# A residual LayerNorm after block attention: the weight loaded first, the sum kept in place, the output built in PSUM and copied out by ScalarE

## The chip, the cores and the metric

The kernel runs on one core of one Trainium2 chip. The metric is the device time in microseconds (us) of one execution: the median of the runs of a kernel. The profile shown is of one further execution, recorded by the hardware profiler. Its engines are PE (TensorE), DVE (VectorE), ACT (ScalarE), POOL (GpSimd) and SP (SyncE, which here only starts DMAs).

## What is computed

`x` is 4 x 1024 x 1024 in float32, so B = 4 batches of S = 1024 rows of H = 1024. Cut to what matters:

```python
block_repr = x.reshape(B, 8, 128, H).sum(axis=2)
keys = jnp.einsum('bnh,kh->bnk', block_repr, Wk)
keys = keys / jnp.sqrt(jnp.mean(keys * keys, -1, keepdims=True) + 1e-6) * rms_weight
attn = jax.nn.softmax(jnp.einsum('bnh,h->bn', keys, cond[1]), axis=-1)
attended = jnp.einsum('bn,bnh->bh', attn, block_repr)
y = x + (attended @ Wo.T)[:, None, :]
mu, var = mean(y, -1), mean((y - mu) ** 2, -1)
out = x + (y - mu) / jnp.sqrt(var + 1e-6) * gamma + beta
```

The projected row, called P below, is one row of 1024 numbers for each batch. It is added to all 1024 rows of the batch before the LayerNorm, and the LayerNorm's result is added to the input `x`.

## The kernel before, in words

The 4096 rows of `x` are 32 tiles of 128 rows by 1024 columns, eight tiles to a batch (tile t = 8 b + j), and all of them stay in SBUF in the tensor `X`, 16.78 MB in one piece. Each of the two weights is 4.19 MB. It is loaded into the place in `X` where batch 2 (Wk) or batch 3 (Wo) will lie later, transposed there by TensorE in 8 blocks (`w_block`, 64 transposes of 128x128 for each weight) into PSUM, and copied to `WkT` and `WoT` by ScalarE (even blocks, out of `psA`) and VectorE (odd blocks, out of `psC`). SyncE's one queue loads, in this order: batch 0, the four small vectors, Wk, Wo, batch 1, then batch 2 when Wk has been transposed and batch 3 when Wo has, and then it stores pairs of finished tiles.

For each batch b there is a "chain" that ends in P: `sums` (TensorE adds the rows of each block, with a column of ones, into `psB`), `r_copy`, `sums_t` and `rt_copy` (transposed block sums in `rT`), `keys` (times WkT), `kk_sum` and `score` (ScalarE and VectorE), `values` (times WoT), `rows`, `row_a`, `key_rms`, `row_b`, `softmax_exp`, `row_c` (a few operations on 8 numbers), `attn_col`, `col_a`, `p_rows` (P on all 128 partitions, in PSUM), `p_copy` (ScalarE, to `Pb`; the semaphore is `p_ready`), and `col_b`, `c_rows`, `rc_copy` (a row that holds P gamma + beta in pieces of bfloat16).

For each tile the kernel before does this:

- ScalarE: `rowsum` (L337), the row sums of x, well ahead of the tile.
- GpSimd: `add_p` (L279), `x2` = X + P, into one of two buffers; it waits for the square of two tiles before.
- ScalarE: `square` (L385), the sum of (x2 - mu) squared. After every fourth tile `first_rstd` (L393, L395) makes a first value of 1/sqrt(var), and GpSimd's `stats` refines it in ten small operations and writes the pieces of rstd and of -mu rstd to `SM`.
- TensorE: `stat_rows` turns these into rows, VectorE copies them to `LT` (L588), and two outer products follow for each tile: `a_tile` puts A = 1 + rstd gamma into `psA`, `c_tile` puts C = rstd (P gamma) - mu rstd gamma + beta into `psC` (both L761, two matmuls of 512 columns each).
- VectorE: `mult` (L592), X = X A, and `add` (L597), X = X + C, which is the output. SyncE stores it.

Every engine works through its own list in the order written, and waits there on semaphores. TensorE's list for a tile is `a_tile(t)`, then a piece of the chain of a later batch (a table, `START` and `TE`, says which piece stands at which of two places per tile), then `c_tile(t - 1)`. `c_tile` waits for the `add` of the tile before, as `psC` is one buffer. The chains of batches 0 and 1 are mostly ahead of the tiles.

## Time and profile before

| | us |
|---|---|
| median of 3 runs (lowest to highest) | 176.93 (176.79 to 177.15) |
| the profiled execution | 177.01 |
| its span, first to last instruction | 175.3 |
| first P ready, GpSimd's first add | 46.15 |
| last operation of VectorE starts | 170.97 |

How to read it: the profiled execution is 1.7 us longer than its span, and nothing in the span explains these 1.7 us; they are taken as fixed. The span has two parts. Up to 46 us the inputs and weights arrive and the first P is made. From then on 32 tiles are worked off, some 3.3 us each, while the chains of the later batches run between them. Matrix times depend on the clock granted to TensorE, which is shown as 1.00 for 2.4 GHz and 0.50 for 1.2 GHz.

### The profile page before, as it was taken

The numbers are of one execution on the slowest core, as the hardware profiler recorded it, in microseconds if no ns is written. First come the engines' busy times: TensorE is split into PE (matmuls) and PEld (weight loads), VectorE is DVE, ScalarE is ACT, GpSimd is POOL, SyncE is SP. The second block draws the span as 40 slices with busy tenths as digits, with TensorE's granted clock in tenths as the row PEclk, the third lists the DMA queues.
The fourth block names the chain that finished last, engine by engine and source line by source line (L and its number), as shares of the span: only waits on it lengthen the run. The fifth ranks groups of instructions, "written<-read, shape, count | busy, mean of one in ns | idle before, by whom it ended". The sixth has DMA issues, their size and how long they took to land.

```text
span 175.3 us, 3353 instructions
## 1 busy us (share of the span) xinstructions
PE 145.1 (83%) x1249; PEld 63.1 (36%) x1249; DVE 114.7 (65%) x191; ACT 101.1 (58%) x209; POOL 95.6 (55%) x134
## 2 busy tenths in 40 slices
PE   3896998998989796999999799973979588878860
PEld 1233897986335422442323442421413001111100
DVE  0340745473220466677959899989489899998972
ACT  2094864445789369999695987968081562510000
POOL 7200000000496798899896589989079989740000
PEclk9999999999699997599999789996555555555555
DMA  3999999999999970060614235516032554345556
GB/s 151 407 417 413 409 407 409 408 410 405 406 409 405 408 306 2 4 241 0 239 78 165 103 140 239 201 44 239 0 147 112 222 210 199 152 196 203 239 225 253
DMA packets 10831, 42.17 MB, mean 241 GB/s; under 512 B 552, under 2 KB 576, under 8 KB 10816
## 3 DMA queue, kind: packets, MB, share of 16 engines
q1 hardware_dynamic: 10816, 41.96, 60.0%
q8 instruction: 10, 0.16, 0.4%
q14 instruction: 5, 0.04, 0.1%
HBM read 25.18 MB, written 16.78 MB: 239 GB/s over the span
## 4 chain that ended last, share of the span: by engine, by line
POOL 30%; PE 26%; DMA 11%; ACT 10%; issue 10%; DVE 6%; SPq 4%; POOLq 0%; DVEq 0%; ACTq 0%
POOL x L279 23%; DMA X<-in_L_cond_Wo_dram 11%; PE psB L692 8%; PE psC L761 5%; DVE X L597 5%; PE psB L673 4%; ACT x L385 4%; SPq L224 3%; ACT rowjunk L337 2%; PE psA L782 2%; PE psC L782 2%; ACT Pb L371 1%; PE psA L761 1%; PE ps L749 1%; PE psA L727 1%
## 5 line engine op out<-in xcount | busy, mean ns | idle before, releaser
L279 POOL TENSOR_TENSOR x<-X,Pb 128x1024 f32<-128x1024 f32 x32 | 74.9, 2368 | 49.3 <-ACT Pb L371 49.3
L385 ACT ACTIVATE x<-x,negmu 128x1024 f32<-128x1024 f32 x32 | 36.6, 1144 | 16.3 <-POOL x L279 16.0
L597 DVE TENSOR_TENSOR X<-X,psC 128x1024 f32<-128x1024 f32 x32 | 39.0, 1218 | 8.8 <-PE psC L761 7.9
L592 DVE TENSOR_TENSOR X<-X,psA 128x1024 f32<-128x1024 f32 x32 | 38.9, 1215 | 2.6 <-PE psA L761 2.5
L337 ACT ACTIVATE rowjunk<-X 128x1024 bf16<-128x1024 f32 x32 | 33.6, 1050 | 7.5 <-DMA X<-in_x_dram 7.2
L761 PE MATMUL psC<-ROWS,LT 96*128 96x512 bf16 x64 | 27.8, 529 | 9.9 <-DVE X L597 9.9
L761 PE MATMUL psA<-ROWS,LT 96*128 96x512 bf16 x64 | 26.9, 515 | 2.4 <-DVE LT L588 0.8
L673 PE MATMUL psB<-X,ones 128*32 128x512 f32 x128 | 17.0, 646 | 1.6 <-DMA X<-in_x_dram 1.6
L692 PE MATMUL psB<-WkT,rT 128*32 128x256 f32 (+1 forms) x320 | 17.2, 352 | 0.0
L692 PE MATMUL psB<-WoT,rT 128*32 128x256 f32 (+1 forms) x320 | 16.3, 339 | 0.0
L761 PEld LDWEIGHTS psC<-ROWS,LT 96*128 96x128 bf16 x64 | 4.7, 109 | 28.3 <-issue 27.9
L761 PEld LDWEIGHTS psA<-ROWS,LT 96*128 96x128 bf16 x64 | 4.8, 107 | 21.5 <-issue 16.1
L692 PEld LDWEIGHTS psB<-WkT,rT 128*32 128x32 f32 x320 | 9.4, 112 | 5.5 <-issue 2.6
L692 PEld LDWEIGHTS psB<-WoT,rT 128*32 128x32 f32 x320 | 9.5, 109 | 4.7 <-issue 2.7
L782 PE MATMUL psA<-identF,X 128*128 128x128 f32 x64 | 8.6, 277 | 1.2 <-DMA X<-in_L_cond_Wo_dram 0.7
L793 PE MATMUL psC<-ROWS 96*128 96x512 bf16 x22 | 7.0, 483 | 2.9 <-POOL ROWS L248 2.9
L506 DVE COPY rT<-psB 128x128 f32<-128x128 f32 x8 | 1.9, 285 | 10.5 <-PE psB L683 10.5
L605 DVE COPY WoT<-psC 128x512 f32<-128x512 f32 x8 | 5.2, 686 | 4.8 <-PE psC L782 4.8
L782 PE MATMUL psC<-identF,X 128*128 128x128 f32 x64 | 8.3, 273 | 0.0
L605 DVE COPY WkT<-psC 128x512 f32<-128x512 f32 x8 | 5.2, 685 | 4.2 <-PE psC L782 4.1
L782 PEld LDWEIGHTS psA<-identF,X 128*128 128x128 f32 x64 | 6.9, 140 | 2.2 <-DMA X<-in_L_cond_Wo_dram 1.0
L782 PEld LDWEIGHTS psC<-identF,X 128*128 128x128 f32 x64 | 7.2, 140 | 0.0
(115 smaller groups left out, 143.3 us busy)
## 6 DMA issues: line engine op xcount, KB each, us to landing
X<-in_x_dram SPq DMA_DIRECT2D x8, 2048.0 KB, 23.5
out_dram<-X SPq DMA_DIRECT2D x15, 1024.0 KB, 4.0
X<-in_L_cond_Wk_dram SPq DMA_DIRECT2D x4, 1024.0 KB, 16.2
X<-in_L_cond_Wo_dram SPq DMA_DIRECT2D x4, 1024.0 KB, 20.2
out_dram<-X SPq DMA_DIRECT2D x2, 512.0 KB, 2.8
x<-in_L_cond_ln_gamma_dram SPq DMA_DIRECT2D x1, 4.0 KB
x<-in_L_cond_ln_beta_dram SPq DMA_DIRECT2D x1, 4.0 KB
x<-in_cond_dram SPq DMA_DIRECT2D x1, 4.0 KB
```

Source lines behind the costliest of these rows:

```text
L224: sp.dma_start(stage(at)[:, k0:k0 + 3:2, :], dram[:, k0:k0 + 3:2, :]).then_inc(landed[m], 16)
L279: pool.tensor_tensor(x2[:, t % 2, :], X[:, t * H:(t + 1) * H], Pb[:, (t // NT % 2) * H:(t // NT % 2 + 1) * H], ALU.add).then_inc(x2_done, 1)
L337: act.activation(rowjunk[:, :], x_tile(b, j), ACT.Copy, scale=-1.0 / H, accum_out=negx[:, bass.ds(b * NT + j, 1)]).then_inc(rowsum_done, 1)
L385: act.activation(x2[:, j % 2, :], x2[:, j % 2, :], ACT.Square, bias=negmu[:, bass.ds(b * NT + j, 1)], accum_out=sqs[:, bass.ds(b * NT + j, ...
L592: dve.tensor_tensor(x_tile(b, j), x_tile(b, j), psA[:, :], ALU.mult).then_inc(mult_done, 1)
L597: dve.tensor_tensor(x_tile(b, j), x_tile(b, j), psC[:, :], ALU.add).then_inc(final_done, 1)
L605: dve.tensor_copy(WT[:, 4 * h:4 * h + 4, k * P:(k + 1) * P], psC[:, h * HALF:(h + 1) * HALF].rearrange("p (c k) -> p c k", c=4)).then_inc( ...
L673: last = mm(psB[32 * q:32 * q + 32, 0:HALF], ones[:, 3 - i:35 - i], X[:, at:at + HALF], start=(i == 0), stop=(i == NT // 2 - 1))
L692: last = mm(psB[32 * q:32 * q + 32, at + lo:at + lo + n], rT[:, c, :], WT[:, c, k:k + n], start=(c == 0), stop=(c == HC - 1))
L761: last = mm(ps[:, f * HALF:(f + 1) * HALF], LT[:, j // G, (j % G) * P:(j % G + 1) * P], ROWS[0:K3, at + f * HALF:at + (f + 1) * HALF], sta ...
L782: last = nc.tensor.transpose(ps[:, c * P:(c + 1) * P], X[:, at:at + P], identF[:, :])
L793: mm(psC[:, 0:HALF], ROWS[0:K3, 0:P], ROWS[0:K3, 0:HALF], start=True, stop=True)
```

## The change

The sums are arranged differently, and the work is handed to other engines:

- y = x + P is made in place in `X`, so there is no `x2`: by VectorE out of PSUM for tiles 0 to 3 (`p_rows` is done a second time into `psA` for them) and by GpSimd for tiles 4 to 31. GpSimd must wait for the row sum of the raw tile, and does no `stats` any more.
- The row sums of tiles 0 to 11 are VectorE's (`reduce_sum`), those of tiles 12 to 31 ScalarE's. All 32 squares stay with ScalarE (`KIND` is "S" for every tile; the code for the other kind, `bn`, is written but never called).
- The output is (y - mu) A + (beta - P) + mu, built in a PSUM slot: `a_tile` writes A, VectorE's `mult` overwrites it with (y - mu) A (one `scalar_tensor_tensor`), `c_tile` adds three rows of beta - P to the same slot, and ScalarE's new `evacuate` adds mu and writes the result to `X`. There is no `add` on VectorE. The two slots are `psC` for even and `psA` for odd tiles; `a_tile(t)` waits for `evacuate(t - 2)`.
- `stats` is VectorE's, in eight small operations, and the copy to `LT` is ScalarE's.
- SyncE loads Wk first, then batch 0, then Wo. TensorE starts with the Wk blocks; `sums(0)` comes after them, `keys(0)` after the first two Wo blocks, in one piece, and the two halves of `values(0)` stand before Wo block 13 and after `attn_col(0)`. The chains of batches 2 and 3 start at places 7 and 20.

```diff
-        START = {1: -10, 2: 4, 3: 20}
-        TE = dict(sums_t=-1, keys=1, values=6, rows=8, sums=8, attn=11, p_rows=12, c_rows=17)
...
+        KIND = ["S"] * T
...
+        SUM_DVE = list(range(0, NT + NT // 2))
+        SUM_ACT = [t for t in S_TILES if t not in SUM_DVE]
+        Y_DVE = G
...
+        CHAIN = {2: 7, 3: 20}
+        TE = dict(sums=0, sums_t=2, keys=3, values=5, rows=6, attn=8, p_rows=9, c_rows=11)
+        VE = dict(rt_copy=3, score=5, row_a=7, row_b=7, row_c=8, col_a=9, col_b=10, rc_copy=12)
+        AE = dict(r_copy=2, kk=5, rms=7, exp=8, v_copy=7, p_copy=10, mu=11)
...
+            load_w(wk_dram, 2, wk_landed, 0)
...
+            for m in range(1, 4):
+                load_w(wk_dram, 2, wk_landed, m)
             load_x(0, 0)
...
             load_x(0, 1)
...
+            for m in range(4):
+                load_w(wo_dram, 3, wo_landed, m)
...
             def add_p(t):
-                if t >= 2:
-                    pool.wait_ge(sq_done, t - 1)
-                pool.tensor_tensor(x2[:, t % 2, :], X[:, t * H:(t + 1) * H],
-                                   Pb[:, (t // NT % 2) * H:(t // NT % 2 + 1) * H], ALU.add).then_inc(x2_done, 1)
...
+                if t in SUM_DVE:
+                    pool.wait_ge(sx_dve, SUM_DVE.index(t) + 1)
+                if t in SUM_ACT:
+                    pool.wait_ge(sx_act, SUM_ACT.index(t) + 1)
+                pool.tensor_tensor(x_tile(t), x_tile(t), Pb[:, (t // NT % 2) * H:(t // NT % 2 + 1) * H],
+                                   ALU.add).then_inc(y_pool, 1)
+            for t in range(Y_DVE, T):
+                if t == Y_DVE or t % NT == 0:
                     pool.wait_ge(p_ready, t // NT + 1)
                 add_p(t)
...
+            def rowsum(t):
+                half_landed(act, t)
+                n = SUM_ACT.index(t)
+                if n:
+                    act.wait_ge(sx_act, n)
+                act.activation(junk[:, 0, :], x_tile(t), ACT.Copy,
+                               accum_out=SX[:, t:t + 1]).then_inc(sx_act, 1)
...
-            def square(b, j):
-                act.wait_ge(x2_done, b * NT + j + 1)
-                act.activation(x2[:, j % 2, :], x2[:, j % 2, :], ACT.Square,
-                               bias=negmu[:, bass.ds(b * NT + j, 1)],
-                               accum_out=sqs[:, bass.ds(b * NT + j, 1)]).then_inc(sq_done, 1)
...
+            def square(t):
+                n = S_TILES.index(t)
+                y_is_there(act, t)
+                if n:
+                    act.wait_ge(sq_done, n)
+                act.activation(junk[:, 1, :], x_tile(t), ACT.Square, scale=-1.0 / 32, bias=mu32[:, t:t + 1],
+                               accum_out=MV[:, t, 1:2]).then_inc(sq_done, 1)
...
+            def lt_copy(g):
+                act.wait_ge(lt_psum, g + 1)
+                if g >= 2:
+                    act.wait_ge(a_ready, (g - 1) * G)
+                act.activation(LT[A_AT:A_AT + KA, g % 2, :], ps6h[A_AT:A_AT + KA, 0:G * P],
+                               ACT.Copy).then_inc(lt_ready, 1)
+            def evacuate(t):
+                act.wait_ge(c_ready, t + 1)
+                act.activation(x_tile(t), slots[t % 2][:, :], ACT.Identity,
+                               bias=MV[:, t, 0:1]).then_inc(final_done, 1)
...
+            summed = 2
+            for t in range(T + 1):
+                if t:
+                    evacuate(t - 1)
+                if t == 1:
+                    p_copy(1)
+                    while summed < len(SUM_ACT) and SUM_ACT[summed] < 2 * NT:
+                        rowsum(SUM_ACT[summed])
                         summed += 1
+                    mean(1)
+                chain_steps(2 * t)
+                if t < T and t % G == G - 1 and t + 1 < T:
+                    lt_copy((t + 1) // G)
+                s = t + LEAD
+                if s < T and KIND[s] == "S":
+                    square(s)
+                if s < T and s % G == G - 1:
+                    first_rstd(s // G)
+                for _ in range(2 if t in (2, 3, 8) else 1):
+                    if t == 0 or summed == len(SUM_ACT):
+                        break
+                    rowsum(SUM_ACT[summed])
+                    summed += 1
+                chain_steps(2 * t + 1)
...
+            def rowsum(t):
+                half_landed(dve, t)
+                dve.reduce_sum(SX[:, t:t + 1], x_tile(t), AX.X).then_inc(sx_dve, 1)
...
-            def mult(b, j):
-                dve.wait_ge(a_ready, b * NT + j + 1)
-                dve.tensor_tensor(x_tile(b, j), x_tile(b, j), psA[:, :], ALU.mult).then_inc(mult_done, 1)
-            def add(b, j):
-                dve.wait_ge(c_ready, b * NT + j + 1)
-                dve.wait_ge(mult_done, b * NT + j + 1)
-                dve.tensor_tensor(x_tile(b, j), x_tile(b, j), psC[:, :], ALU.add).then_inc(final_done, 1)
...
+            def mult(t):
+                dve.wait_ge(a_ready, t + 1)
+                ps = slots[t % 2]
+                dve.scalar_tensor_tensor(out=ps[:, :], in0=x_tile(t), scalar=MV[:, t, 0:1], in1=ps[:, :],
+                                         op0=ALU.subtract, op1=ALU.mult).then_inc(mult_done, 1)
...
-                if m == 1:
-                    a_rows()
-                if m == HC + 3:
-                    score(0)
-                if m == HC + 5:
-                    row_a(0)
+            w_copy(HC + 1)
+            rowsum(5)
+            w_copy(HC + 3)
+            score(0)
+            rowsum(6)
+            row_a(0)
+            w_copy(HC + 5)
+            rowsum(7)
...
-            def outer(b, j, ps, at, ready, freed):
-                t = b * NT + j
-                pe.wait_ge(lt_ready, NG * b + j // G + 1)
-                if t:
-                    pe.wait_ge(freed, t)
+            def a_tile(t):
+                if t % G == 0:
...
+                if t >= 2:
+                    pe.wait_ge(final_done, t - 1)
+                j = t % G
...
-            def c_tile(b, j):
-                outer(b, j, psC, H, c_ready, final_done)
+                    last = mm(slots[t % 2][:, f * HALF:(f + 1) * HALF],
+                              LT[A_AT:A_AT + KA, t // G % 2, j * P:(j + 1) * P],
+                              ROWS[A_AT:A_AT + KA, f * HALF:(f + 1) * HALF], start=True, stop=False,
+                              skip_group_check=True)
+                last.then_inc(a_ready, 1)
+            def c_tile(t):
+                if t % NT == 0:
+                    pe.wait_ge(rc_ready, t // NT + 1)
+                pe.wait_ge(mult_done, t + 1)
+                lo = C_AT[t // NT % 2]
+                for f in range(2):
+                    last = mm(slots[t % 2][:, f * HALF:(f + 1) * HALF], ONE3[lo:lo + KC, :],
+                              ROWS[lo:lo + KC, H + f * HALF:H + (f + 1) * HALF], start=False, stop=True,
+                              skip_group_check=True)
+                last.then_inc(c_ready, 1)
...
-            for m in range(HC + 2, HC + 6):
-                w_block(m)
+            for part in range(4):
...
             rows(0)
             w_copied(HC + 4)
-            w_block(HC + 6)
-            w_block(HC + 7)
             times_w(HALF, WoT, 0, P, range(HC), None)
+            for m in range(HC + 5, 2 * HC):
+                w_block(m)
+            attn_col(0)
             w_copied(2 * HC)
             times_w(HALF, WoT, P, P, range(HC), v_done)
-            attn_col(0)
             p_rows(0)
+            p_wide(0, psA, p_again, p_again)
...
+            for t in range(T):
+                if t + 1 < T:
+                    a_tile(t + 1)
+                if t == 0:
+                    c_rows(1)
+                if t % G == 2 and t + 2 < T:
+                    stat_rows((t + 2) // G)
                 chain_steps(2 * t)
-                if t:
-                    c_tile(*divmod(t - 1, NT))
+                c_tile(t)
                 chain_steps(2 * t + 1)
```

What this makes of TensorE's list at the end of the program, where only tiles are left. First the kernel before, tiles 26 to 31; L761 is `a_tile` where it writes `psA` and `c_tile` where it writes `psC`; `final_done` is counted up by VectorE's `add`.

```order
L761 MATMUL psA<-ROWS,LT 128x512 [waits mult_done,lt_ready]
L761 MATMUL psA<-ROWS,LT 128x512
L761 MATMUL psC<-ROWS,LT 128x512 [waits final_done,lt_ready]
L761 MATMUL psC<-ROWS,LT 128x512
L761 MATMUL psA<-ROWS,LT 128x512 [waits mult_done,lt_ready]
L761 MATMUL psA<-ROWS,LT 128x512
```

And the changed kernel, four pairs of two matmuls in the same part of the program, where `final_done` is counted up by ScalarE's `evacuate`; L840 is `a_tile`, L852 is `c_tile`.

```order
L840 MATMUL psC<-ROWS,LT 128x512 [waits final_done]
L840 MATMUL psC<-ROWS,LT 128x512
L852 MATMUL psA<-ROWS,ONE 128x512 [waits mult_done]
L852 MATMUL psA<-ROWS,ONE 128x512
L840 MATMUL psA<-ROWS,LT 128x512 [waits final_done]
L840 MATMUL psA<-ROWS,LT 128x512
L852 MATMUL psC<-ROWS,ONE 128x512 [waits mult_done]
L852 MATMUL psC<-ROWS,ONE 128x512
```

What moved: the wait for the finished tile, which stood at `c_tile`, stands at the `a_tile` of the next tile, and the `c_tile` of the present one is queued right behind it.

The second place is ScalarE's list while chain 2 runs. Before (L337 is `rowsum`, L385 `square`, L355 `kk_sum`, L393 and L395 `first_rstd`):

```order
L385 ACTIVATE x,sqs<-x,negmu 128x1024 [waits x2_done]
L337 ACTIVATE rowjunk,negx<-X 128x1024 [waits rowsum_done]
L385 ACTIVATE x,sqs<-x,negmu 128x1024 [waits x2_done]
L355 ACTIVATE Pb,st<-psB 128x256 [waits x2_done,k_done]
L337 ACTIVATE rowjunk,negx<-X 128x1024 [waits rowsum_done,x_landed2_1]
L385 ACTIVATE x,sqs<-x,negmu 128x1024 [waits x2_done]
L393 ACTIVATE r<-sqs,eps_col 128x4 [waits sq_done]
L395 ACTIVATE r<-r 128x4 [waits r0_step]
```

The changed kernel (L404 is `evacuate`, L383 `square`, L327 `rowsum`, L343 `kk_sum`, L347 and L349 `key_rms`, L338 `v_copy`, L399 `lt_copy`):

```order
L404 ACTIVATE X<-psA,MV 128x1024 [waits c_ready]
L343 ACTIVATE kjunk,st<-psB 128x256 [waits k_done]
L383 ACTIVATE junk,MV<-X,mu 128x1024 [waits sq_done,y_pool]
L327 ACTIVATE junk,SX<-X 128x1024 [waits sx_act,x_landed2_1]
L404 ACTIVATE X<-psC,MV 128x1024 [waits c_ready]
L347 ACTIVATE ROWS<-ps 1x8 [waits row_step]
L349 ACTIVATE ROWS<-ROWS 1x8 [waits row_act]
L338 ACTIVATE Vb<-psB 128x256 [waits v_done]
L399 ACTIVATE LT<-ps 10x512 [waits a_ready,lt_psum]
L383 ACTIVATE junk,MV<-X,mu 128x1024 [waits sq_done,y_pool]
L327 ACTIVATE junk,SX<-X 128x1024 [waits sx_act,x_landed3_0]
```

What moved: each tile has a third operation on 1024 columns, and the copies to `LT`, which were VectorE's, stand among them.

The third place is TensorE's list where chain 2 makes its keys, in the changed kernel (L770 is `keys`, L761 `sums_t`); before, a quarter of the keys stood at one place.

```order
L840 MATMUL psC<-ROWS,LT 128x512 [waits final_done]
L840 MATMUL psC<-ROWS,LT 128x512
L770 MATMUL psB<-WkT,rT 32x256 [waits rt_copied]
L770 MATMUL psB<-WkT,rT 32x256 x7
L770 MATMUL psB<-WkT,rT 32x256 [waits rt_copied]
L770 MATMUL psB<-WkT,rT 32x256 x7
L852 MATMUL psA<-ROWS,ONE 128x512 [waits mult_done]
L852 MATMUL psA<-ROWS,ONE 128x512
```

What moved: the quarters are taken in pairs, and the pair at an even place stands between an `a_tile` and the `c_tile` behind it.

## Rows read from the trace of the kernel before

**Rows 1.** The page: span, and busy time by engine.

```profile
span 175.3 us, 3353 instructions
PE 145.1 (83%) x1249; PEld 63.1 (36%) x1249; DVE 114.7 (65%) x191; ACT 101.1 (58%) x209; POOL 95.6 (55%) x134
```

**Rows 2.** The page: the chain that ended last, by engine and line.

```profile
POOL 30%; PE 26%; DMA 11%; ACT 10%; issue 10%; DVE 6%; SPq 4%; POOLq 0%; DVEq 0%; ACTq 0%
```

**Rows 3.** The page: groups; busy us, mean ns, then idle before and releaser.

```profile
L279 POOL TENSOR_TENSOR x<-X,Pb 128x1024 f32<-128x1024 f32 x32 | 74.9, 2368 | 49.3 <-ACT Pb L371 49.3
L385 ACT ACTIVATE x<-x,negmu 128x1024 f32<-128x1024 f32 x32 | 36.6, 1144 | 16.3 <-POOL x L279 16.0
L597 DVE TENSOR_TENSOR X<-X,psC 128x1024 f32<-128x1024 f32 x32 | 39.0, 1218 | 8.8 <-PE psC L761 7.9
L337 ACT ACTIVATE rowjunk<-X 128x1024 bf16<-128x1024 f32 x32 | 33.6, 1050 | 7.5 <-DMA X<-in_x_dram 7.2
```

**Rows 4.** The chain that ended last, the head: start us, us, what.

```profile
8.00 20.08 DMA X<-in_L_cond_Wo_dram
...
37.99 3.63 PE psB L692 x128
41.62 0.43 PE ps L715 x2
...
44.95 1.12 ACT Pb L371 x2
46.15 9.38 POOL x L279 x4
```

**Rows 5.** The same chain, a stretch while chain 2 runs.

```profile
86.76 0.86 PE psB L673 x8
87.62 0.54 PE psC L761 x2
88.16 1.00 PE psB L692 x16
```

**Rows 6.** Groups by line and shape, ScalarE.

```profile
L371 ACT ACTIVATE Pb<-psB 128x1024 f32<-128x1024 f32 x3 | 3.0, 1016 | 4.7 <-PE ps L731 4.7
L344 ACT ACTIVATE RB<-psB 128x512 f32<-128x512 f32 x4 | 2.4, 597 | 4.3 <-PE psB L673 4.2
L355 ACT ACTIVATE Pb<-psB 128x256 f32<-128x256 f32 x4 | 1.5, 370 | 0.0
```

**Rows 7.** Groups by line and shape, VectorE.

```profile
L565 DVE TENSOR_TENSOR ps<-ps,GB 128x8 f32<-128x8 f32 x4 | 0.7, 175 | 2.4 <-PE ps L731 2.3
```

**Rows 8.** Timeline of ScalarE, one stretch: start us, us, instruction.

```profile
66.81 1.04 ACT L337 ACTIVATE rowjunk<-X 128x1024 bf16<-128x1024 f32 x1
...
67.85 1.13 ACT L385 ACTIVATE x<-x,negmu 128x1024 f32<-128x1024 f32 x1
...
68.99 1.00 ACT L371 ACTIVATE Pb<-psB 128x1024 f32<-128x1024 f32 x1
```

**Rows 9.** Timeline of all engines, the last tiles.

```profile
157.82 1.03 PE L761 MATMUL psC<-ROWS,LT 96*128 96x512 bf16 x2
...
158.64 1.06 PE L761 MATMUL psA<-ROWS,LT 96*128 96x512 bf16 x2
...
160.25 1.01 PE L761 MATMUL psC<-ROWS,LT 96*128 96x512 bf16 x2 [0.55 <-DVE X L597]
161.30 1.22 DVE L597 TENSOR_TENSOR X<-X,psC 128x1024 f32<-128x1024 f32 x1
...
170.97 1.22 DVE L597 TENSOR_TENSOR X<-X,psC 128x1024 f32<-128x1024 f32 x1 [1.19 <-PE psC L761]
```

**Rows 10.** Windows: engines' busy time, then TensorE's granted clock, DMA.

```profile
83.00:88.00 5.00, 4.44 (x50) 1.76 (x50) 4.84 (x10) 3.32 (x10) 4.22 (x12) 1.00 0.54 213
130.00:140.00 10.00, 7.76 (x29) 2.01 (x29) 8.98 (x13) 3.73 (x6) 9.22 (x14) 0.50 0.51 205
156.00:172.00 16.00, 11.00 (x30) 1.92 (x29) 13.51 (x13) 0.00 (x0) 0.67 (x4) 0.50 0.56 222
```

566 lines of the change are left out of this document (286 added, 280 removed).

## Prediction, made before the changed kernel ran

> **What bounds the kernel now.** I read the page first. TensorE has the largest busy share, 83% [rows 1], but busy matmuls say little, so I went to the chain that ended last: GpSimd has 30% of it and TensorE 26% [rows 2]. The groups say why. GpSimd's add takes 2.37 us per tile and is idle only where it waits for a P (49.3 us, most of it before the first one at 46.15 [rows 4]); ScalarE's square waits 16 us for that add; VectorE needs 1.22 us per tile for the add and as much for mult, and ScalarE 2.2 us for square and row sum, which leaves it much room [rows 3]. So the tiles run at GpSimd's pace, with chains between them on TensorE. After GpSimd is through, the last tiles run at the loop add, `c_tile`, add: the `c_tile` matmuls start at 157.82 and 160.25, one tile is 1.01 us of them and 1.22 us of VectorE in turn, 2.43 us with the hand-overs [rows 9]. The reader should see one more thing there: TensorE's granted clock is 0.50, the lower level of 1.2 GHz, although it is 69% to 78% busy; it is 1.00 only where chain work fills the list [rows 10].
>
> **ScalarE's new load.** Back to back, a row sum occupies ScalarE for 1.04 us and a square for 1.14 [rows 8]. No row has the eviction (PSUM to SBUF, float32, bias from a column). Nearest are the P copy, PSUM to SBUF without such a bias, 1.016, and the square, with it, 1.144 [rows 3, 6]. The square is 0.094 longer than the row sum, both out of SBUF, so I take 1.016 + 0.094 = 1.11 for the one who waits for it, 1.04 for the next in ScalarE's list (an operation starts about 0.1 before the one ahead of it is recorded as over); the bounds are 1.02 and 1.15. The Trainium skill, page "ScalarE: Activation LUTs", section "What ACT_TABLE_LOAD costs", gives 280 + 0.833 N ns with a bias column, so 1.13 for N = 1024 as an estimate; by it the sum would be 0.4 us longer, and the trace agrees with its difference of 93 ns between the two kinds.
>
> After the first P copy ScalarE still has 32 squares (36.5), 20 row sums (20.8), 32 evictions (33.3), 8 first_rstd of 0.55 (4.4), 8 LT copies of 0.5 (4.0, between the 256 and 512 columns of [rows 6]), 4 means of three small operations (3.4), 3 P copies (3.0), 3 r copies (1.8) and for three chains kk_sum, v_copy, key_rms, exp of 1.55 together (4.7): 112 us, were it never idle. Before, all of ScalarE's large operations together, the head's among them, were 36.6 + 33.6 = 70 us and some [rows 3].
>
> **Head.** The bytes ahead of Wo are the same, so its first quarter lands at 28.1 as now [rows 4]. But `sums(0)` now ends shortly before, and after a thin stretch at the lower clock; I put block 8 at 29.5 (+1.4, an estimate: one half of the sums at the lower clock). All of `keys(0)` then stands behind it, half of it ran ahead of Wo before: +1.9 (two of the quarters of 1.0 in [rows 5]). VectorE has a row sum between its copies, ahead of `row_b`: a reduction of 1024 columns, not in the trace, bounded by 0.9 and by an add's 1.22 [rows 3]; +1.1. Before, the softmax row was ready when both halves of the values were (37.99 + 3.63, then the column at 41.62 [rows 4]); now the second half stands behind `attn_col`: half of 3.63, +1.8. P is ready at 46.15 + 6.2 = 52.3.
>
> **Chain 1 until the first eviction.** TensorE's list decides. The second `p_rows` ends at 52.9. Sums 5.0 (57.9; four of 0.86, longer at the lower clock), r_copy, transposes and rT 1.5, meanwhile `c_rows`; keys 3.7 from 60.0 (63.7); a quarter of values (64.6); then `stat_rows` waits for squares 0 to 3, which stand behind `r_copy(1)` on ScalarE (58.6 + 4.8 + 0.6), and eight small VectorE steps of about 0.22 (0.175 and a gap [rows 7]): 66.5. Rest of values and rows 3.0 (69.5), a_tile(0), softmax row, column and P rows to 74.0, a_tile(1) 74.5, col_b and c_rows 75.8, c_tile(0), and eviction 0 starts at 76.5. Eviction 0 stands ahead of p_copy(1) on ScalarE, so that is late too.
>
> **Tiles 1 to 3** are ScalarE's: eviction, P copy, 3 row sums, mean, square, first_rstd (7.8); then 4.35 and 4.9 with two row sums each. Eviction 3 starts at 76.5 + 17.05 = 93.5.
>
> **Tiles 4 to 15.** The period is the larger of two. ScalarE's is 3.2 and its chain pieces. TensorE's: the piece at the odd place beside eviction t - 1 (1.25 with its wait), `a_tile(t + 1)` 0.5, the piece at the even place, `c_tile(t)` 0.6 (0.54 each pair [rows 5]). A pair of quarters is 1.75 of sums or 1.9 of keys or values [rows 5]; at an even place it is exposed. I get 4.6, 4.2, 4.8, 6.2 (a wait for row_a, then key_rms, v_copy, LT copy), 5.4 (two row sums, P copy), 4.7, 4.1, 5.1, 4.8, 5.7, 3.2, 5.8: 58.6. The clock is 1.00 in dense work only [rows 10], so the first sums of each chain may run at half speed: none to 3.5 us more, I take 1.75. Eviction 15 starts at 153.9.
>
> **Tiles 16 to 31.** No chain is left. `a_tile(t + 1)` waits for eviction t - 1, and `c_tile(t)` is queued behind it, so eviction t can't start before eviction t - 1 (1.11), a hand-over (0.12), both pairs (1.88, from 157.82 to 159.70 [rows 9]) and 0.05: 3.16 us, against 2.2 of ScalarE's own work. Mult (1.22) is beside it, with 1.8 to spare. Every fourth tile the LT copy stands between (0.55, three times), and at another fourth `stat_rows` waits for VectorE's eight steps (0.4, four times). 16 x 3.16 + 1.65 + 1.6 = 53.8; eviction 31 starts at 207.7. Rows have both clock levels; I take 0.50, because the list is 60% full here and was granted 0.50 at 78% [rows 10]. The Trainium skill, page "TensorE: Matmul & The Clock Gate", section "A second HAM failure mode: psum-queue depth-cycling", says that small gaps between matmul groups which cycle PSUM buffers bring the clock down; the trace agrees.
>
> **Sum.** 52.3 + 24.2 + 17.05 + 60.35 + 53.8 = 207.7; eviction 1.1; last store as before, 175.3 - 172.2 = 3.1 [rows 1, 9]: a span of 211.9. With the 1.7 outside the span: **213.6 us**. The sum is made against the profiled execution of 177.01, which is the median of 176.93 but for 0.1. What the change removes, GpSimd's stats and waits and VectorE's add, lay on engines that now wait: GpSimd has 28 x 2.37 = 66 us over 120, VectorE one operation per tile. Their price is nothing, hidden by ScalarE and the loop; without that cover GpSimd's would be 2.37 per tile.
>
> **Rivals.**
> 1. The clock stays at 1.00 in tiles 16 to 31. Loop 2.3 and ScalarE 2.45 (its share of first_rstd and LT copies in it): 10 x 2.45 + 6 x 2.3 + 3 = 41.3, so 201 us. For it: a gain per tile of 0.8; against it: [rows 10]. Chance 0.18.
> 2. Pieces at even places cost less than I count, as they fall into ScalarE's own time: tiles 4 to 15 at ScalarE's load of 49 us, 202 us; with rival 1, 190. For it: ScalarE is loaded anyway; against it: the queue order. Chance 0.15.
> 3. Faster: ScalarE is never idle after the first P, because evictions find their `c_tile` done. 52.3 + 112 + 3.1 + 1.7 = 169 us, GpSimd, VectorE and TensorE all being less loaded than before. It decides if ScalarE's idle time after the first P stays under 8 us. For it: 112 us of work is little more than what it had; against it: in tiles 26 to 31, where it has only evictions, the loop alone leaves it idle 6 x 2.1 = 12. Chance 0.06.
> 4. Worse: the lower clock also through the chains, and more waits for small steps: 225 us. Chance 0.07.
> 5. No change: the head's loss and the tiles' gain cancel. 0.02.
>
> **Numbers.** My forecast has 0.52, with 205 to 222 us for itself; it is slower in all of that. Within 0.2% (0.35 us) nothing can be told from no change. The range goes from rival 2 to above the forecast: 194 to 222 leaves out rival 3, the joint case 190, and rival 4. Faster 0.06, same 0.02, slower 0.92.
>
> **What would show it.** In the changed profile: ScalarE with the largest share in the chain that ended last; first P copy ending near 52; eviction 0 at 76; evictions 3.2 apart from tile 16 on, each released by `c_tile`, and `a_tile` released by the eviction, clock 0.50; GpSimd under 45% busy. Wrong would make me: evictions under 2.5 apart at the end, a first P before 48, or an eviction far from 1.1.

## The result, and the profile after

The changed kernel takes 225.47 us (median of 4 runs, 222.22 to 229.68) against 176.88 us (176.79 to 177.15) for the kernel before: 1.264 times the time, 95% interval 1.250 to 1.278. The direction was forecast, the size was not: 225.5 is 11.9 us above the predicted 213.6 and 3.5 us above the range. It is the figure of rival 4, which had a chance of 0.07. The four runs of the changed kernel lie 7.5 us apart, those of before 0.4 us; that too needs an explanation. Ratios and their intervals, here and below, are of the fast runs alone (within 1.5% of the kernel's fastest, the profiled execution left out, and none is given where only one is left), while medians and ranges are of all runs, so 1.264 is not quite the quotient of the two medians, 1.275.

The page of the changed kernel, its first lines, the granted clock in 40 slices, and the chain that ended last by engine; they answer to [rows 1, 2].

```profile
span 224.1 us, 3063 instructions
PE 152.2 (68%) x1139; PEld 67.5 (30%) x1139; DVE 101.5 (45%) x228; ACT 128.1 (57%) x229; POOL 69.5 (31%) x50
PEclk9969889965589975555559955599955555555555
PE 45%; ACT 20%; issue 11%; DVE 11%; DMA 10%; SPq 2%; ACTq 0%
```

The profiled execution took 225.91 us. GpSimd has left the chain (it had 30%), and most of its part has gone to TensorE, 45% against 26%; ScalarE, which I had expected to have the largest share, has 20%. TensorE has only 7 us more of busy time than before and 110 matmuls fewer.

The groups, with the same columns as [rows 3]:

```profile
L309 POOL TENSOR_TENSOR X<-X,Pb 128x1024 f32<-128x1024 f32 x28 | 64.9, 2356 | 119.4 <-ACT Pb L360 119.4
L383 ACT ACTIVATE junk<-X,mu 128x1024 bf16<-128x1024 f32 x32 | 36.6, 1142 | 0.7
L654 DVE SCALAR_TENSOR_TENSOR psC<-X,MV,psC 128x1024 f32<-128x1024 f32 x16 | 20.6, 1287 | 22.8 <-PE psC L840 22.7
L404 ACT ACTIVATE X<-psC,MV 128x1024 f32<-128x1024 f32 x16 | 17.8, 1113 | 19.9 <-PE psC L852 19.7
L404 ACT ACTIVATE X<-psA,MV 128x1024 f32<-128x1024 f32 x16 | 17.7, 1109 | 6.6 <-PE psA L852 6.4
L530 DVE TENSOR_REDUCE SX<-X 128x1 f32<-128x1024 f32 x12 | 14.0, 1211 | 1.6 <-DMA X<-in_x_dram 1.6
```

Everybody waits. GpSimd is idle 119 us for a P, VectorE's `mult` waits for `a_tile` (L840), and the eviction (L404) waits 26 us for `c_tile` (L852). The new operations themselves cost what was predicted: the eviction 1.11 us, the row sum on VectorE 1.21 (1.1 was taken).

The chain that ended last, in the head (start us, us, what), for [rows 4]:

```profile
4.76 21.36 DMA X<-in_x_dram
26.17 3.62 PE psB L752 x16
...
41.76 0.60 PE psC L867 x4
42.39 1.29 DVE WoT L663 x2
43.68 1.13 DVE SX L530
45.94 0.25 DVE ROWS L573
46.22 1.29 DVE WoT L663 x2
47.73 0.25 DVE ROWS L582
48.03 0.79 PE ps L793 x2
48.82 3.62 PE psB L770 x64
...
56.44 1.21 PE psA L800 x4
57.69 1.22 PE psA L800 x4
58.92 5.99 PE psB L752 x32
```

L752 is `sums`, L867 a transpose of `w_block`, L663 a copy to `WoT`, L530 the row sum, L770 keys and values, L793 `attn_col`, L800 `p_rows`. The second half of `values(0)` waits from 44.5 us to 48.8 us: VectorE does a row sum (43.68), small operations of the softmax row, its last copy to `WoT` and two more small operations, and TensorE can't go on without `attn_col`. When it goes on, half of values takes 3.62 us, where both halves took 3.63 before [rows 4].

The same chain while chain 2 runs, for [rows 5]:

```profile
103.65 3.57 PE psB L752 x16
107.22 0.97 PE psC L852 x2
108.22 1.12 ACT X L404
109.39 1.03 PE psC L840 x2
110.42 3.57 PE psB L770 x32
113.99 0.96 PE psA L852 x2
114.95 3.51 PE psB L770 x32
```

Here is the order that the change makes: a pair of quarters stands between an `a_tile` and the `c_tile` behind it, and the eviction waits for the whole of it (the sums at 103.65, then `c_tile` and the eviction at 108.22). And each pair takes 3.5 us; two quarters of [rows 5] are 1.72 (sums) and 2.0 (keys). The windows (engines' busy time, TensorE's granted clock, share of the DMA engines, GB/s), for [rows 10]:

```profile
44.00:46.00 2.00, 0.54 (x5) 0.29 (x3) 1.80 (x7) 0.00 (x0) 0.00 (x0) 1.00 1.02 408
48.00:52.00 4.00, 3.97 (x66) 3.45 (x66) 3.11 (x5) 0.00 (x0) 0.00 (x0) 0.50 1.03 411
84.00:100.00 16.00, 5.62 (x24) 1.21 (x28) 4.98 (x11) 15.61 (x29) 13.91 (x7) 0.50 0.16 66
100.00:118.00 18.00, 17.75 (x104) 4.79 (x96) 4.63 (x13) 10.11 (x18) 4.62 (x2) 0.50 0.20 77
118.00:122.00 4.00, 4.00 (x60) 2.18 (x56) 1.63 (x3) 3.03 (x7) 0.00 (x0) 0.97 0.46 183
```

From 84 to 100 us ScalarE is busy 15.61 of 16 us and TensorE 5.62: this is the stretch of tiles 0 to 2. The clock is at the lower level, 1.2 GHz, and in this profile it stays there for the next 18 us, although TensorE is busy 17.75 of them; the sums and keys of chain 2 are done when it rises.

Last, the timeline of the last tiles, for [rows 9]:

```profile
211.43 0.60 PE L840 MATMUL psA<-ROWS,LT 10*128 10x512 bf16 x1 [1.24 <-ACT X L404]
211.56 0.60 PE L852 MATMUL psC<-ROWS,ONE 3*128 3x512 bf16 x1
211.83 0.63 PE L840 MATMUL psA<-ROWS,LT 10*128 10x512 bf16 x1
211.96 0.63 PE L852 MATMUL psC<-ROWS,ONE 3*128 3x512 bf16 x1
212.63 1.11 ACT L404 ACTIVATE X<-psC,MV 128x1024 f32<-128x1024 f32 x1 [1.26 <-PE psC L852]
214.91 1.11 ACT L404 ACTIVATE X<-psA,MV 128x1024 f32<-128x1024 f32 x1 [1.17 <-PE psA L852]
```

The loop is the predicted one, eviction, `a_tile`, `c_tile`, eviction, at clock 0.50. But the evictions are 2.28 us apart, not 3.16: the two pairs of matmuls start 0.13 us apart and run side by side.

### The profile page after: what moved, and what is told of

It reads as the page before. It is cut to its first block, busy times and chain, and to the rows that moved or that the text cites. A ratio compares the mean times of both kernels' runs of the same rounds, so it can differ in the third digit from the quotient of the medians.

```text
span 224.1 us, 3063 instructions
## 1 busy us (share of the span) xinstructions
PE 152.2 (68%) x1139; PEld 67.5 (30%) x1139; DVE 101.5 (45%) x228; ACT 128.1 (57%) x229; POOL 69.5 (31%) x50
## 4 chain that ended last, share of the span: by engine, by line
PE 45%; ACT 20%; issue 11%; DVE 11%; DMA 10%; SPq 2%; ACTq 0%
PE psB L770 13%; DMA X<-in_x_dram 10%; PE psB L752 8%; ACT X L404 6%; ACT junk L383 5%; PE psA L840 4%; PE psC L840 4%; PE psC L852 3%; PE psB L800 3%; ACT junk L327 3%; DVE psC L654 2%; ACT LT L399 2%; DVE WoT L663 2%; PE ps L825 1%; PE ps L793 1%
## 5 line engine op out<-in xcount | busy, mean ns | idle before, releaser
L309 POOL TENSOR_TENSOR X<-X,Pb 128x1024 f32<-128x1024 f32 x28 | 64.9, 2356 | 119.4 <-ACT Pb L360 119.4
L383 ACT ACTIVATE junk<-X,mu 128x1024 bf16<-128x1024 f32 x32 | 36.6, 1142 | 0.7
L654 DVE SCALAR_TENSOR_TENSOR psC<-X,MV,psC 128x1024 f32<-128x1024 f32 x16 | 20.6, 1287 | 22.8 <-PE psC L840 22.7
L840 PE MATMUL psA<-ROWS,LT 10*128 10x512 bf16 x32 | 15.5, 582 | 21.2 <-ACT X L404 19.7
L404 ACT ACTIVATE X<-psC,MV 128x1024 f32<-128x1024 f32 x16 | 17.8, 1113 | 19.9 <-PE psC L852 19.7
L840 PE MATMUL psC<-ROWS,LT 10*128 10x512 bf16 x32 | 14.7, 556 | 20.5 <-ACT LT L399 12.9
L752 PE MATMUL psB<-X,ones 128*32 128x512 f32 x128 | 24.6, 907 | 5.1 <-DMA X<-in_x_dram 5.1
L654 DVE SCALAR_TENSOR_TENSOR psA<-X,MV,psA 128x1024 f32<-128x1024 f32 x16 | 20.6, 1285 | 10.3 <-PE psA L840 10.3
L404 ACT ACTIVATE X<-psA,MV 128x1024 f32<-128x1024 f32 x16 | 17.7, 1109 | 6.6 <-PE psA L852 6.4
L327 ACT ACTIVATE junk<-X 128x1024 bf16<-128x1024 f32 x20 | 20.9, 1047 | 0.5
L770 PE MATMUL psB<-WkT,rT 128*32 128x256 f32 x256 | 18.4, 443 | 0.1
L770 PE MATMUL psB<-WoT,rT 128*32 128x256 f32 (+1 forms) x320 | 17.6, 368 | 0.0
L852 PE MATMUL psA<-ROWS,ONE 3*128 3x512 bf16 x32 | 15.2, 571 | 1.3 <-DVE psA L654 1.3
L852 PE MATMUL psC<-ROWS,ONE 3*128 3x512 bf16 x32 | 15.3, 574 | 0.0
L530 DVE TENSOR_REDUCE SX<-X 128x1 f32<-128x1024 f32 x12 | 14.0, 1211 | 1.6 <-DMA X<-in_x_dram 1.6
L770 PEld LDWEIGHTS psB<-WoT,rT 128*32 128x32 f32 x320 | 11.8, 122 | 3.7 <-issue 1.5
L840 PEld LDWEIGHTS psA<-ROWS,LT 10*128 10x128 bf16 x32 | 2.0, 103 | 33.3 <-ACT X L404 32.5
L840 PEld LDWEIGHTS psC<-ROWS,LT 10*128 10x128 bf16 x32 | 2.0, 103 | 31.8 <-ACT LT L399 18.1
L770 PEld LDWEIGHTS psB<-WkT,rT 128*32 128x32 f32 x256 | 8.6, 124 | 9.2 <-issue 4.0
L752 PEld LDWEIGHTS psB<-X,ones 128*32 128x32 f32 x128 | 5.5, 147 | 18.6 <-issue 13.5
## 6 DMA issues: line engine op xcount, KB each, us to landing
X<-in_L_cond_Wo_dram SPq DMA_DIRECT2D x4, 1024.0 KB, 20.3
```

The lines of the kernel that those rows point to most:

```text
L309: pool.tensor_tensor(x_tile(t), x_tile(t), Pb[:, (t // NT % 2) * H:(t // NT % 2 + 1) * H], ALU.add).then_inc(y_pool, 1)
L327: act.activation(junk[:, 0, :], x_tile(t), ACT.Copy, accum_out=SX[:, t:t + 1]).then_inc(sx_act, 1)
L383: act.activation(junk[:, 1, :], x_tile(t), ACT.Square, scale=-1.0 / 32, bias=mu32[:, t:t + 1], accum_out=MV[:, t, 1:2]).then_inc(sq_done, 1)
L404: act.activation(x_tile(t), slots[t % 2][:, :], ACT.Identity, bias=MV[:, t, 0:1]).then_inc(final_done, 1)
L530: dve.reduce_sum(SX[:, t:t + 1], x_tile(t), AX.X).then_inc(sx_dve, 1)
L654: dve.scalar_tensor_tensor(out=ps[:, :], in0=x_tile(t), scalar=MV[:, t, 0:1], in1=ps[:, :], op0=ALU.subtract, op1=ALU.mult).then_inc(mult_ ...
```

## The experiments

The theory after the result had three parts. **Q**: the order of TensorE's queue, with a chain piece and a waiting `a_tile` ahead of `c_tile`, costs most. **H**: the order of the head costs the rest. **C**: the granted clock multiplies both, as each gap is followed by work at 0.50. The rivals: **S**, ScalarE is simply overloaded (128 us of work); and that the clock alone does it, so that filling the gaps would give the time back.

| edit | median (range) | ratio to before | first P | eviction 0 | 15 | 31 |
|---|---|---|---|---|---|---|
| changed kernel | 225.5 (222.2 to 229.7) | 1.264 | 57.9 | 83.9 | 174.3 | 219.6 |
| the same again | 225.5 (222.5 to 229.0) | 1.260 (1.254 to 1.267) | 58.6 | 84.7 | 175.1 | 220.4 |
| `c_tile` first | 203.9 (200.8 to 207.9) | 1.151 (1.145 to 1.156) | 51.8 | 75.3 | 154.3 | 194.4 |
| head of before | 216.1 (215.2 to 217.8) | 1.224 (1.217 to 1.231) | 46.1 | 77.9 | 163.7 | 208.9 |
| both | 198.1 (195.8 to 199.0) | 1.112 (1.105 to 1.119) | 46.3 | 73.2 | 151.5 | 191.7 |
| both, 8 tiles' variance on VectorE | 199.2 (195.9 to 199.4) | | 46.3 | 75.9 | 151.0 | 193.1 |
| 8 tiles' variance on VectorE alone | 215.3 (213.9 to 231.2) | 1.214 (1.205 to 1.222) | 60.6 | 86.7 | 178.9 | 224.9 |
| the same, second time | 223.0 (216.8 to 225.2) | | 57.2 | 83.7 | 170.7 | 216.7 |
| both, 12 tiles on VectorE, chains earlier | 193.2 (192.6 to 193.7) | 1.092 (1.088 to 1.095) | 45.9 | 75.6 | 142.3 | 186.8 |

The marks are of the one profiled execution of each kernel: GpSimd's first add, and the starts of evictions 0, 15 and 31.

### The same kernel again

> The changed kernel once more, nothing altered. Question: is TensorE's lower clock while chain 2 runs (granted 0.50 from 84 to 118 us although its list is full from 99 on) a property of the kernel or of one execution? If of the kernel: time 222 to 230, clock 0.50 over the sums and keys of chain 2 again, the pair of sum quarters at 3.6 us. If chance: in this execution the sums of chain 2 run at 1.00, some 7 us shorter there.

225.51 us. The clock was 0.52 from 100 to 120 us again (0.54 in the first profile), so the low stretch in chain 2 comes back. It doesn't come each time, though: section C has ten profiles side by side.

### Q: `c_tile` first

```diff
             for t in range(T):
+                chain_steps(2 * t)
+                c_tile(t)
                 if t + 1 < T:
...
-                chain_steps(2 * t)
-                c_tile(t)
                 chain_steps(2 * t + 1)
```

> TensorE's list is changed alone: c_tile(t) ahead of a_tile(t + 1), the chain piece of the even place ahead of both, the stat_rows behind both. So an eviction never waits for the a_tile that waits for the eviction before. Theory of the queue order: every fourth tile at the end falls from 4.0 and 3.0 to about 2.4 us, 16 tiles from 45 to 38; while chains run eviction, a_tile and pieces overlap, 6 to 9 us less: 210 us. Rival, ScalarE's load: 3 us less at most, 222.

203.91 us: 21.6 us less, the largest effect of any edit, and more than expected. The groups of its page show the eviction's wait for `c_tile`, 26 us in the changed kernel and 12 in this one:

```profile
L404 ACT ACTIVATE X<-psC,MV 128x1024 f32<-128x1024 f32 x16 | 17.8, 1109 | 8.1 <-PE psC L852 8.0
L404 ACT ACTIVATE X<-psA,MV 128x1024 f32<-128x1024 f32 x16 | 17.7, 1109 | 4.3 <-PE psA L852 4.1
```

The timeline, chain 2: the same pair of key quarters at the upper clock, and `c_tile` beside the `a_tile` behind it.

```profile
98.66 1.93 PE L770 MATMUL psB<-WkT,rT 128*32 128x256 f32 x32 [0.96 <-DVE rT L537]
100.52 0.39 PE L852 MATMUL psA<-ROWS,ONE 3*128 3x512 bf16 x1
100.53 0.39 PE L840 MATMUL psC<-ROWS,LT 10*128 10x512 bf16 x1
```

Not all of the 21.6 is the queue's. The head's code is the same, yet the first P came at 51.8 in this profile and at 54.2 to 60.6 in six others. With the head of before, where the first P is at 46 each time, the same edit moves 216.07 to 198.08. Of the 17.3 us between the two profiles chain 1 has 4.7, tiles 1 to 15 have 7.5 and the tail 5.1; in chain 1 the clock has a share that wasn't separated (0.72 against 0.81; the other profile with both repairs, at 0.73, is only 2.0 ahead there). In the tail `c_tile(t)` no longer waits behind `a_tile(t + 1)` for eviction t - 1; two tiles then share one loop, and the last evictions are 2.46 apart where they had been 2.28, but the groups of four take 10.2 us instead of 12.0, since ScalarE's and VectorE's steps between them are hidden.

### H: the head in the order of before

```diff
+            load_x(0, 0)
             for at, src in ((0, gamma), (HC, beta)):
...
-            for m in range(1, 4):
-                load_w(wk_dram, 2, wk_landed, m)
-            load_x(0, 0)
             load_x(0, 1)
...
+            sums(0, 0)
+            sums(0, 1)
...
+            times_w(0, WkT, 0, P, range(HC), None)
...
-            attn_col(0)
             w_copied(2 * HC)
             times_w(HALF, WoT, P, P, range(HC), v_done)
+            attn_col(0)
             p_rows(0)
```

VectorE's row sums, the copies of both engines and the unread matmuls at the start (22 instead of 8, as in the kernel before) are put back too.

> Only the head goes back to the order of before: batch 0 lands ahead of Wk, the block sums, the two halves of keys(0) and both halves of values(0) stand on TensorE where they stood, VectorE's row sums of batch 0 are spread between its copies and behind the softmax. Everything from the first P on is the changed kernel's. Theory that the order of the head costs 10 us (first P at 57.6 instead of 46.2, less in executions with the better clock): first P near 47, whole time 215 with little spread at the head. Rival, what is won at the head is lost again since later stages wait for other things: 222 or more.

216.07 us, 9.4 less by the medians and some 7 by the ratios, near what was expected. Its first P is at 46.05, where the kernel before has it [rows 4]; the spread shrinks from 7.5 us to 2.6.

Two smaller edits ask which part of the head it was. The first moves VectorE's row sums 5 to 7 behind the softmax row and the second half of values ahead of `attn_col`:

```diff
-            rowsum(5)
...
-            rowsum(6)
...
-            rowsum(7)
-            row_b(0)
             w_copy(HC + 7)
+            row_b(0)
...
-            attn_col(0)
             w_copied(2 * HC)
             times_w(HALF, WoT, P, P, range(HC), v_done)
+            attn_col(0)
```

> Wk stays first. In the head VectorE's row sums of tiles 5, 6 and 7 stand behind the softmax row instead of between its copies, the copy of block 15 stands ahead of row_b, and on TensorE the second half of values(0) ahead of attn_col(0). Theory: TensorE's gap from 44.0 to 48.0 us goes and with it the fall of the clock, first P at 50 to 51, whole time 218. Rival, the late sums(0) at the lower clock are what costs: first P at 55, whole time 223.

225.94 us (216.22 to 228.31), a miss: the gap stayed, and the first P came at 58.3. The timeline of ScalarE in this kernel names the other half of the knot.

```profile
47.00 0.20 ACT L353 ACTIVATE ROWS<-ROWS 1x8 f32<-1x8 f32 x1 [6.20 <-DVE ROWS L573]
47.12 0.18 ACT L353 ACTIVATION_READ_ACCUMULATOR ROWS<-ROWS 1x1 f32 x1
47.32 1.08 ACT L413 ACTIVATE WoT<-psA 128x512 f32<-128x512 f32 x2
```

ScalarE waits 6.2 us in `softmax_exp` with the copy of block 14 queued behind it, and values need that copy. So the copy goes ahead as well:

```diff
-            softmax_exp(0)
             w_copy(HC + 6)
+            softmax_exp(0)
```

> As the run with the row sums behind the softmax row and attn_col behind the values, and ScalarE's copy of block 14 ahead of softmax_exp(0) too, which kept the gap on TensorE open there. Theory: both queues had to be cleared; V's second half starts at 45.5 instead of 48.5, at the upper clock, first P at 51, whole time 217. Rival: the gap stays for a third reason, 225.

219.29 us (217.33 to 223.03; ratio 1.236, 1.228 to 1.243). The gap is short now, and the timeline of TensorE shows half of values in 1.95 us:

```profile
47.13 1.95 PE L767 MATMUL psB<-WoT,rT 128*32 128x128 f32 x64 [1.04 <-DVE WoT L663]
```

The first P came at 53.8. By the medians the two queues around the softmax row hold some 6 of the head's 9.4 us, by the ratios some 5 of 7; what is left goes with the load order. The split is a rough one, as the first P of the unaltered head lay between 51.8 and 60.6 by itself.

### C: filling the gaps alone

Eight matmuls whose result nobody reads, after `c_tile` of tiles 1 and 2:

```diff
+            def fill(t):
+                if t not in (1, 2):
+                    return
...
+                for _ in range(8):
+                    mm(psB[:, 0:HALF], ROWS[0:K3, 0:P], ROWS[0:K3, 0:HALF], start=True, stop=True)
...
                 c_tile(t)
+                fill(t)
```

> Eight matmuls of 512 columns that nobody reads are put behind the c_tile of tiles 1 and 2 (into psB, free there), so that TensorE's list is full ahead of chain 2. Theory of the clock: chain 2 starts at 1.00, pairs of quarters take 1.8 instead of 3.6 us, evictions 3 to 6 are 4.5 instead of 6.8 apart, together 6 to 8 us less: 218 us. Rival, ScalarE's load or the waits of small steps set these tiles: no change, 225. Rival, the clock is not raised by such filling: 225 or 1 us more.

223.26 us (218.91 to 226.24): inside the spread of the changed kernel, so inconclusive. Its window shows TensorE twice as busy and no better clock at that place:

```profile
84.00:100.00 16.00, 11.56 (x33) 2.89 (x32) 4.07 (x11) 15.33 (x28) 13.53 (x6) 0.50 0.16 66
100.00:118.00 18.00, 17.43 (x150) 5.80 (x148) 7.27 (x16) 13.14 (x24) 4.99 (x3) 0.76 0.29 114
```

The clock rises earlier in chain 2 here, but it also does so in six other profiles without this filling, so nothing follows from it.

And 18 unread matmuls in TensorE's gap from 22 to 26 us:

```diff
+            sums(0, 0)
+            sums(0, 1)
+            w_copied(HC)
+            warm(18)
+            sums(0, 2)
+            sums(0, 3)
```

> Eighteen matmuls of 512 columns that nobody reads fill TensorE's idle time between the first and the second half of sums(0), 22 to 26 us; nothing else is changed. Theory: part of the head's loss is the clock, which falls in that gap in most executions, so the second half of the sums takes 3.6 instead of 1.9 us; kept up, the first P comes at 54 to 55 instead of 57 to 60 in every execution, and the time is 221. Rival, the gap from 44 to 48 us decides the later clock, and what is won at 26 is lost there: 225.

222.54 us (217.95 to 223.3). The windows of its profile:

```profile
20.00:44.00 24.00, 21.44 (x250) 13.73 (x250) 14.66 (x23) 4.59 (x11) 0.00 (x0) 1.00 1.02 409
48.00:56.00 8.00, 7.34 (x72) 4.72 (x64) 4.34 (x4) 1.35 (x2) 0.00 (x0) 0.50 1.03 408
```

Here the clock was 1.00 across the filled gap, and it fell after the next one, at 44 to 48 us, as in the changed kernel. Filling one gap didn't carry the clock across the other. The first P came at 56.4, where 54 to 55 was expected, and the medians are 3 us apart with ranges that overlap.

So neither filling shows what the clock costs. The profiles themselves do. Ten of them have the tile order of the changed kernel, and between evictions 3 and 6 TensorE has the same chain pieces in all ten, the second half of chain 2's sums, its keys and its values. In all ten the granted clock is 0.50 from eviction 0 to eviction 3; behind that it differs:

| profiles | evictions 3 to 6, us | clock | evictions 9 to 12, us | clock |
|---|---|---|---|---|
| changed kernel; the same again | 20.2; 20.2 | 0.58; 0.58 | 16.6; 16.6 | 0.81; 0.81 |
| 8 tiles' variance on VectorE | 20.2 | 0.58 | 20.7 | 0.65 |
| `c_tile` with 64 rows (below); head of before | 16.4; 15.5 | 0.80; 0.82 | 16.9; 16.7 | 0.80; 0.80 |
| 8 unread matmuls; the two edits around the softmax row | 16.5; 15.9; 15.8 | 0.79; 0.79; 0.80 | 20.3; 20.3; 20.3 | 0.66; 0.66; 0.66 |
| 18 unread matmuls; 8 tiles on VectorE, second time | 13.4; 13.4 | 0.96; 0.99 | 21.9; 22.3 | 0.59; 0.59 |

The lower clock costs up to 6.8 us in chain 2 and up to 5 us where chain 3 starts, and no profile has 13.4 and 16.6 together. One and the same kernel (8 tiles on VectorE) had 20.2 and 13.4, so this isn't a property of the list alone.

### S: less work for ScalarE

Odd tiles of batches 2 and 3 take their variance from VectorE (the code `bn`, which the change leaves unused), which takes 8 squares and 8 row sums from ScalarE, 17.7 us (busy 110.4 us instead of 128.1):

```diff
-        KIND = ["S"] * T
+        KIND = ["S"] * (2 * NT) + ["S", "B"] * NT
```

> The odd tiles of batches 2 and 3 get their mean and variance on VectorE (two bn_stats and one bn_aggr), so ScalarE has 8 squares and 8 row sums less, 17.5 us of its 112. Theory that ScalarE's load is the bound: 17 us less, 208. Theory that TensorE's list order and clock are the bound: only the tiles where ScalarE is late (7 to 9, 13 to 15) gain, 3 to 6 us, 220; the last 16 tiles, where ScalarE waits, gain nothing.

215.33 us is the median of five runs; four lie from 213.9 to 217.0, the profiled one at 231.2, so its profile doesn't stand for the others. The same kernel once more:

> The kernel with the odd tiles of batches 2 and 3 on VectorE once more, for a profile of an ordinary execution (its first profile was its slowest run, 231 us against a median of 215). Theory that ScalarE's load costs nothing by itself: the 10 us that its median gained come from TensorE's clock, first eviction and chain tiles earlier at a higher granted clock, and the tiles where ScalarE is late gain 3 to 6 us. Rival, ScalarE's load: the gain lies in tiles 7 to 15 and 16 to 31, at the same granted clock.

223.01 us (216.78 to 225.18). The tail of its profile is 45.9 us from eviction 15 to 31, against 45.2 with all squares on ScalarE: less work for ScalarE, and no faster. Ahead of it, evictions 7, 9 and 15 come 1.05, 0.43 and 0.74 us sooner after the one before than in the changed kernel. That is 2.2 us; the 8 to 10 us by which the first round's unprofiled runs were faster aren't explained, as no profile caught one of them. With the queue and the head repaired the comparison has little scatter:

> Three edits together: c_tile ahead of a_tile on TensorE, the odd tiles of batches 2 and 3 by bn_stats on VectorE, and the head in the order of before. If the three costs are separate they add up from 225: -22, -10 and -10, so 183. If they share one cover, 190 to 195.

> c_tile ahead of a_tile and the head in the order of before, ScalarE keeps all variances. With the run that also gives odd tiles to VectorE (199.2) it tells what ScalarE's load costs once the other two are gone. If the two costs are separate: 225.5 - 22 - 9.4 = 194. Theory that ScalarE's load is then the bound: 200 or more, above the run with VectorE's share. Rival, the chains' small steps are the bound: 199, no difference.

199.2 us with ScalarE relieved (195.87 to 199.4), 198.08 without (195.83 to 198.98): no difference. So with the two repairs the squares and row sums of batches 2 and 3 aren't the bound, and S falls as the main cause. For the changed kernel as it stands it isn't excluded as a smaller one, and tiles 1 to 3 do run at ScalarE's pace: in the last version, where the odd tiles of batch 1 leave ScalarE too, eviction 1 follows eviction 0 after 5.71 us instead of 7.86. Both kernels are slower than expected, the first by 4 to 16 us and the second by 4; see below what stays open.

### Do the two pairs of matmuls overlap?

`c_tile` reads three rows of `ROWS`, 0 to 2 for even batches and 64 to 66 for odd ones, and `a_tile` ten rows, 32 to 41. In this kernel `c_tile` of even batches reads 64 rows, 61 of them times zero, and so lies over `a_tile`'s rows; odd batches stay as they were. `ONE3` (in the trace `ONE`) gets a second plane for that, with zeros beside the ones.

```diff
-                    last = mm(slots[t % 2][:, f * HALF:(f + 1) * HALF], ONE3[lo:lo + KC, :],
-                              ROWS[lo:lo + KC, H + f * HALF:H + (f + 1) * HALF], start=False, stop=True,
+                    last = mm(slots[t % 2][:, f * HALF:(f + 1) * HALF], ONE3[lo:lo + n, t // NT % 2, :],
+                              ROWS[lo:lo + n, H + f * HALF:H + (f + 1) * HALF], start=False, stop=True,
```

> The c_tile matmuls of batches 0 and 2 read 64 rows (partitions 0 to 63, zeros beside the three rows) instead of 3, so they share 32 rows of the array with a_tile, which reads partitions 32 to 41; those of batches 1 and 3 stay as they are. Theory that a_tile and c_tile run beside each other because they use different rows of the array: in tiles 16 to 22 an a_tile and the c_tile behind it take 1.9 us instead of 1.0, evictions there 3.2 apart instead of 2.3, those of tiles 24 to 31 as now. Rival, they overlap for another reason (both operands wait in the queue): no difference between the two batches.

223.96 us (two runs, 222.28 and 225.65). What counts is inside its one profile, the timeline of TensorE at the border of batches 2 and 3:

```profile
192.67 1.03 PE L842 MATMUL psC<-ROWS,LT 10*128 10x512 bf16 x2 [1.82 <-ACT LT L399]
193.63 1.03 PE L855 MATMUL psA<-ROWS,ONE 64*128 64x512 bf16 x2
195.87 0.60 PE L842 MATMUL psA<-ROWS,LT 10*128 10x512 bf16 x1 [1.21 <-ACT X L404]
195.97 0.58 PE L855 MATMUL psC<-ROWS,ONE 3*128 3x512 bf16 x1
```

With 64 rows the pairs follow each other and the evictions are 3.20, 3.20, 3.72 and 3.81 us apart; with 3 rows they run together, and it is 2.32 to 3.98 again, 2.28 at the end. The predicted 3.16 is about what the loop costs without the overlap, 3.20.

### A version that beats both?

Both repairs, odd tiles of batches 1 to 3 on VectorE, and the chains at places 5 and 18:

```diff
-        KIND = ["S"] * T
+        KIND = ["S"] * NT + ["S", "B"] * (3 * NT // 2)
...
-        CHAIN = {2: 7, 3: 20}
+        CHAIN = {2: 5, 3: 18}
```

> c_tile ahead of a_tile, the head in the order of before, the odd tiles of batches 1, 2 and 3 on VectorE, and the chains of batches 2 and 3 two places earlier. ScalarE then has 112 - 26 = 86 us. If the chains' place matters, the late P of batches 2 and 3 come 5 to 8 us sooner: 190 to 193; if only the first eviction and the loop at the end count: 197.

193.2 us (192.55 to 193.7), the fastest of the changed kind, still 1.092 times the kernel before. No version tried beats that one. Which of the two further edits brought the 5 us against both repairs alone wasn't separated.

## Why the prediction was right in direction and wrong in size

| stretch | predicted | measured | miss |
|---|---|---|---|
| first P | 52.3 | 57.9 | +5.6 |
| chain 1, to eviction 0 | 24.2 | 26.0 | +1.8 |
| tiles 1 to 3 | 17.05 | 17.5 | +0.5 |
| tiles 4 to 15 | 60.35 | 72.9 | +12.5 |
| tiles 16 to 31 | 53.8 | 45.2 | -8.6 |
| eviction 31 to the end | 4.2 | 4.5 | +0.3 |

**What held.** The order of TensorE's list costs most: moving `c_tile` ahead gives 18 to 22 us. GpSimd's and VectorE's savings bought no time that shows. The eviction is 1.11 us. Tiles 1 to 3 run at ScalarE's pace (7.85, 4.41 and 5.28 us between evictions, for 7.8, 4.35 and 4.9). The loop of the tail has the predicted members and the predicted clock.

**Tiles 4 to 15, the step that failed.** I allowed 1.75 us for the clock, on the ground that it is 1.00 in dense work. By the chain's rows the second pair of sums and both pairs of keys of chain 2 run at 0.50, 1.85 and 3.1 us more than at the upper clock, and the four pairs of outer products between them take 1.0 each instead of 0.54, 1.8 more: 6.7 us. That is the 6.8 us by which evictions 3 to 6 differ between the profiles at 0.58 and those at 0.96 and 0.99. The first pair of sums, for which I had made the allowance, also took 3.64 us, but beside eviction 3, where it cost nothing. The first sums of chain 3 add 1.9. Then the P rows and their column in chains 2 and 3 (130.10 to 133.68, 167.06 to 170.56) take 3.5 us each, where those of chain 1, at the upper clock, take 2.0: 3.0 more. Together 11.6 of the 14.3 us that the clock and all else took. The allowance should have been worked out with the list stretched: the change makes TensorE wait for ScalarE in tiles 0 to 2, the clock is at the lower level there in all ten profiles, and in this one it wasn't back until 18 us of dense work had passed. Why it comes back sooner in others isn't known.

**The head, mis-sized.** Predicted marks: block 8 at 29.5, measured 30.96, since all of the second half of the sums took 3.6 us at clock 0.54 (TensorE had been idle from 22 to 26 us, waiting for `x`). The second half of values was priced at 1.8 us; behind the second gap it took 3.6. The wait for the softmax row I had not seen at all: I had read that row as ready early, but its small operations are spread over two queues, with VectorE's row sums and both engines' weight copies between them. Closing that gap gives some 6 us by the medians, the order of before all 9.4. In chain 1, behind it, the sums took 5.99 us where I had 5.0.

**Tiles 16 to 31, wrong the other way.** I added the `a_tile` pair and the `c_tile` pair, 1.88 us; side by side they take 1.03 and a start 0.13 later, 1.16. The kernel before could not show it, as its outer products read 96 rows [rows 9]. The Trainium skill states it, page "TensorE: Matmul & The Clock Gate", section "Part 3: Packing small matmuls — row/col tiling": small matmuls whose operands lie on different groups of array rows run at the same time. The timeline agrees (211.43 and 211.56 us are the starts of two such matmuls), and the kernel with 64 rows shows both cases. Against that the small steps were under-sized. Three times (I had counted four) an eviction comes 3.99 us after the one before, 1.7 above the base where I had taken 0.4, because VectorE's eight small operations and `stat_rows` stand ahead of its `c_tile`. The eviction behind it is 0.6 to 0.75 late, as the LT copy stands on the path (twice with a square behind it), 0.59 us long and 0.65 with its hand-over (0.55 taken). And three evictions come 2.71 us after the one before, 0.43 above the base, because there a square and `first_rstd` fill ScalarE itself. 16 x 2.28 + 3 x 1.7 + 2.1 + 3 x 0.43 + 0.25 of small rests = 45.2.

**The rivals.** Rival 1 (clock 1.00 in the tail) is refuted, the clock was 0.50; its time per tile came about by another way. Rival 2 (pieces at even places hidden) is refuted: tiles 4 to 15 take 72.9 us, and 61.4 with `c_tile` first, where ScalarE's load is 49. Rival 3 (ScalarE never idle) too: ScalarE is idle 26 us for `c_tile` alone. Rival 4 said in one line what happened, the lower clock through the chains and more waits for small steps. That its figure was met is in part luck: two misses of +12.5 and -8.6 us partly hid each other; without the overlap the kernel would be near 233 us, an estimate (tiles 16 to 23 took 27.9 us with 64 rows and 24.0 with 3; twice the difference on 225.5).

**What stays open.** The two repairs bring 198 us, and 21 us to the kernel before remain. Between the first and the last output operation the kernel before needs 102 us (VectorE's adds, 68.81 to 170.97), the kernel with both repairs 118, the last version 111. In the kernel with both repairs ScalarE is busy 22.8 of the 24 us from 76 to 100, and the granted clock is 0.73, 0.84 and 0.50 in the three stretches of 20 us behind that; how much each has of the rest wasn't separated. Nor is it known why the runs with 8 tiles on VectorE, the two repairs left out, lay at 214 to 217 us in one round and mostly at 223 to 225 in the next. What makes the clock fall or rise in one execution and not in the next isn't settled either.

## What to carry to other kernels

In an engine's list, don't put an instruction that waits for a consumer's last step ahead of the one that the consumer needs next, and count what stands between the two at its full price. When an edit opens a gap on TensorE, price the work behind it at both clock levels, not only at the rows of the dense kernel: here it ran at the lower one for anything between all and almost none of the stretch, 6.8 us apart. Before adding up small matmuls, look at which rows of the array each reads: here the sum was right only where they shared rows.

## What the runs showed of the hardware

- TensorE can be busy 17.75 of 18 us and stay at the granted clock of 0.50 (100 to 118 us of the changed kernel).
- The same code reached its first P at 57.9, 58.6, 57.2, 60.6, 54.2 (the kernel with 64 rows), 51.8 (`c_tile` first) and 57.9 us (8 unread matmuls) in seven profiles; their edits touch next to nothing ahead of that mark. The spread of the time is smaller where the head has no such gaps: the changed kernel spreads over 7.5 us, the head of before over 2.6, the last version over 1.1.
- Two consecutive pairs of matmuls with 10 and with 3 rows, on different rows of the array, take 1.16 us together (211.43 to 212.59) at the granted clock of 0.50; with 10 and 64 rows, which overlap, they take 1.99 (192.67 to 194.66).
